# A first, empty turn for TensorE's loop over pairs of tiles

## The chip, the cores and the metric

One core of a Trainium2 chip. The metric is the time of one execution on the device in microseconds, as the median of several runs. Engines: PE (TensorE), DVE (VectorE), ACT (ScalarE), POOL (GpSimd) and SP (SyncE). Each has its own sequencer, which reads instructions, carries out branches and register arithmetic itself, and puts the others into the engine's queue.

## What is computed

One graph attention layer over 8192 nodes of 256 features, with a full 8192 x 8192 adjacency matrix of int32:

```python
h = jnp.maximum(_layernorm(x, axis=-1), 0.0)
# _L0_gnn_ref(inp=h, adj, W1, b1, a1, a2, b2):
h = inp @ W1 + b1
e = jax.nn.leaky_relu((h @ a1)[:, None] + (h @ a2)[None, :] + b2, ALPHA)
attention = jnp.where(adj > 0, e, jnp.float32(-1000000000000.0))
attention = jax.nn.softmax(attention, axis=1)
h_prime = attention @ h
# and the result of the layer is x + jax.nn.elu(h_prime)
```

## The kernel before

**Stages.** First h is computed and kept, together with the two attention numbers of each row. Then the 8192 rows are sorted into 64 tiles of 128 rows by the sign that e can have in them: a list in which e is positive for every neighbour (PLUS alone), a list in which the sign differs (mixed, both kinds), and a list in which e is negative (MINUS alone). `lists[0]` and `lists[1]` are the tile numbers at which the second and the third list begin, known only at run time. For each kind a table in SBUF holds h weighted by the exponential of each column's number, as a high and a low fp16 part. With this the softmax of a tile is a product of a 0/1 matrix, the adjacency, with a table.

**One tile.** POOL gathers the tile's rows of adj by indirect DMA in four quarters (`load_adj`, line 395). DVE makes 0/1 masks in fp8 of each quarter (`make_masks`, line 842; lines 834 and 839 for mixed tiles) and transposes them (`turn`, line 869). TensorE multiplies the transposed masks with the table: `matmuls` issues 128 matmuls, each with its weight load, over 64 chunks of columns and the two parts (line 1151). ACT copies the sums out of PSUM, DVE adds the low part (`tile_sum`), divides and finishes (`numerator`, `result`), and POOL stores the rows. Tiles 2G and 2G + 1 use two sets of PSUM banks and two slots for transposed masks.

**Order on TensorE.** The loop over G calls `even(G * 2)` and `odd(G * 2 + 1)`, printed below. The code of even holds three lists of 128 matmuls one behind the other: PLUS (line 1171, with the last matmul in line 1173 or 1176), MINUS of a mixed tile (line 1178), and MINUS alone (line 1181). A PLUS tile runs the first, and the branch written at line 1172 then jumps over the other two. The code of odd holds three lists too: line 1188, from which the branch of line 1186 jumps over the others, and lines 1194 and 1198. The loop's own arithmetic and branch are at line 1200. All of it is real code that is read from memory: six lists of 128 matmuls with 128 weight loads.

**Waits.** `wait_alone` waits for a semaphore in an instruction of its own (line 288). Where a semaphore is waited for, its count is offset by a credit given at the start (`CREDIT`), so that no waited value is zero or below. TensorE waits for `s_sum` (the sum of the tile two back), `s_tlast` (four transposes a tile, counted up), in mixed tiles also for `s_tfirst`, and it counts `s_mlast` at each tile's end. DVE's first transpose of tile T waits until tile T - 2 is through its matmuls, by `s_mlast`; ACT's copy of a tile waits for that tile's `s_mlast`.

Of the kernel before, what the change touches and what calls it, by code (L numbers as in the profile page):

```python
# [58 lines left out]
TABLE_SHIFT = 8.0 * 0.6931471805599453  # L59
ROUND = 12582912.0  # L60
MIXED, ONE_PLUS, ONE_MINUS = 0, 1, 2
CREDIT = {"s_last": 4, "s_tlast": 4, "s_mlast": 2, "s_mfirst": 1, "s_sum": 2, "s_half": 1,
          "s_low": 2}


def adjacency_attention(nc, x, adj, w1, b1, a1, a2, b2, out):
# [10 lines left out]
    PAIRS = TILES // 2  # L77
# [16 lines left out]
    with ctx:  # L94
# [3 lines left out]
        def sem(name):  # L98
            return ctx.enter_context(nc.semaphore(name))
# [162 lines left out]
        s_low = sem("s_low")  # L262
        s_adj = [sem(f"s_adj{g}") for g in range(QUADS)]
        s_first = sem("s_first")
        s_last = sem("s_last")
        s_psi = sem("s_psi")
        s_tfirst = sem("s_tfirst")
        s_tlast = sem("s_tlast")
        s_mfirst = sem("s_mfirst")
        s_mlast = sem("s_mlast")  # L270
# [4 lines left out]
        s_sum = sem("s_sum")  # L275
# [3 lines left out]
        s_half = sem("s_half")  # L279
# [5 lines left out]
        def wait_alone(eng, semaphore, value):  # L285

            eng.wait_ge(semaphore, value)
            eng.sem_inc(s_passed, 1)
# [11 lines left out]
        def bank_of(b, what):  # L300

            return 1 if what == ONE_MINUS and b == 1 else 0
# [143 lines left out]
        def _(act):  # L446
# [52 lines left out]
            def scale(c, j, m0, o, nth):  # L499
                act.wait_ge(s_low, j + (CREDIT["s_low"] - 1))  # L500
                for k in range(TB):
                    nc.scalar.activation(scaled[:, o, k, 0:F], h32[:, m0 + k, 0:F], ACT.Copy,  # L502
                                         scale=fac_low[:, c, bass.ds(m0 + k, 1)])
                nc.scalar.activation(scaled[:, o, :, F], fac_low[:, c, bass.ds(m0, TB)], ACT.Copy).then_inc(s_sca, 1)
                act.wait_ge(s_sca, nth)
# [33 lines left out]
            def tile(T, b, what):  # L539
                act.wait_ge(s_mlast, T + (1 + CREDIT["s_mlast"]))  # L540
                act.wait_ge(s_sum, T + (CREDIT["s_sum"] - 1))
                first = nc.scalar.activation(parts[:, b, 0, :], acc[b][bank_of(b, what)][HIGH][:, 0:FD], ACT.Copy)  # L542
                if what == MIXED:
                    nc.scalar.activation(parts[:, b, 1, :], acc[b][1][HIGH][:, 0:FD], ACT.Copy,
                                         scale=gamma[:, bass.ds(T, 1)]).then_inc(s_copy, 1)
                else:
                    first.then_inc(s_copy, 1)
                act.wait_ge(s_num, T + 1)
                act.wait_ge(s_half, T + CREDIT["s_half"])
                nc.scalar.activation(ex, parts[:, b, 0, 0:F], ACT.Exp, scale=rden[:, :])  # L550
                nc.scalar.activation(pos, parts[:, b, 0, 0:F], ACT.Relu, scale=rden[:, :]).then_inc(s_elu, 1)  # L551
# [31 lines left out]
        def _(dve):  # L583
# [7 lines left out]
            def link(ins):  # L591
                chain[0] += 1
                ins.then_inc(s_dve, 1)
                dve.wait_ge(s_dve, chain[0])

            for name, semaphore in (("s_last", s_last), ("s_tlast", s_tlast), ("s_sum", s_sum),
                                    ("s_half", s_half), ("s_low", s_low)):
                dve.sem_inc(semaphore, CREDIT[name])
            link(nc.vector.memset(eps_col[:, :], EPS))
            link(nc.vector.memset(zero[:, :], 0.0))  # L600
# [222 lines left out]
            def make_masks(T, g, what, c):  # L823
                dst = masks[:, g, :, :].rearrange("p w e -> p e w")
                src = adj_ring[:, g, :].rearrange("p (e w) -> p e w", e=PACK)
                if c == PLUS or what != MIXED:
                    wait_alone(dve, s_adj[g], T * 16 + 16)
                    wait_alone(dve, s_tlast, T * 4 + (g + 1))
                else:
                    wait_alone(dve, s_tfirst, T * 4 + (g + 1))  # L830
                if what == MIXED:
                    if c == PLUS:

                        nc.vector.scalar_tensor_tensor(out=dst, in0=src, scalar=psi_now[:, g:g + 1],  # L834
                                                       in1=tau[:, :].rearrange("p (e w) -> p e w", e=PACK), op0=ALU.min,
                                                       op1=ALU.is_gt, saturate=False).then_inc(s_first, 1)
                    else:

                        nc.vector.scalar_tensor_tensor(out=dst, in0=src, scalar=0.0, in1=dst, op0=ALU.is_gt,  # L839
                                                       op1=ALU.subtract, saturate=False).then_inc(s_last, 1)  # L840
                else:
                    nc.vector.tensor_scalar(dst, src, 0, None, ALU.is_gt, saturate=False).then_inc(s_last, 1)  # L842

            def slot_free(T, b, what, c, behind):

                if what == MIXED and c == MINUS:
                    dve.wait_ge(s_mlast, T + CREDIT["s_mlast"])
                elif what == MIXED:
# [210 lines left out]
        def _(pe):  # L1059
# [88 lines left out]
            def matmuls(b, where, slot_, c, some):  # L1148
                for k in some:
                    m, a = k // 2, k % 2  # L1150
                    last = nc.tensor.matmul(acc[b][where][a][:, 0:FD], turned[:, slot_, m % PB, :, m // PB],  # L1151
                                            tables[:, c, m, a, 0:FD], start=(m == 0), stop=(m == CH - 1))
                return last
# [3 lines left out]
            def minus_ready(T):  # L1157
                wait_alone(pe, s_low, 2 * STEPS + CREDIT["s_low"])
                wait_alone(pe, s_tlast, T * 4 + (4 + CREDIT["s_tlast"]))

            def even(T):
                pe.wait_ge(s_sum, T + (CREDIT["s_sum"] - 1))
                with pe.If(T < lists[1]):
                    with pe.If(T < lists[0]):
                        wait_alone(pe, s_tlast, T * 4 + (4 + CREDIT["s_tlast"]))
                    with pe.Else():
                        wait_alone(pe, s_tau, 1)
                        wait_alone(pe, s_tfirst, T * 4 + 4)
                    for j in range(STEPS):
                        pe.wait_ge(s_low, j + 1 + CREDIT["s_low"])  # L1170
                        matmuls(0, 0, 0, PLUS, ALL[2 * TB * j:min(2 * TB * (j + 1), 2 * CH - 1)])
                    with pe.If(T < lists[0]):
                        matmuls(0, 0, 0, PLUS, ALL[-1:]).then_inc(s_mlast, 1)
                        pe.sem_inc(s_mfirst, 1)
                    with pe.Else():
                        matmuls(0, 0, 0, PLUS, ALL[-1:]).then_inc(s_mfirst, 1)
                        minus_ready(T)
                        matmuls(0, 1, 1, MINUS, ALL).then_inc(s_mlast, 1)
                with pe.Else():
                    minus_ready(T)  # L1180
                    matmuls(0, 0, 0, MINUS, ALL).then_inc(s_mlast, 1)
                    pe.sem_inc(s_mfirst, 1)

            def odd(T):
                pe.wait_ge(s_sum, T + (CREDIT["s_sum"] - 1))
                with pe.If(T < lists[0]):
                    wait_alone(pe, s_tlast, T * 4 + (4 + CREDIT["s_tlast"]))
                    matmuls(1, 0, 1, PLUS, ALL).then_inc(s_mlast, 1)
                    pe.sem_inc(s_mfirst, 1)
                with pe.Else():  # L1190
                    with pe.If(T < lists[1]):
                        wait_alone(pe, s_tau, 1)
                        wait_alone(pe, s_tfirst, T * 4 + 4)
                        matmuls(1, 0, 0, PLUS, ALL).then_inc(s_mfirst, 1)
                    with pe.Else():
                        pe.sem_inc(s_mfirst, 1)
                    minus_ready(T)
                    matmuls(1, 1, 1, MINUS, ALL).then_inc(s_mlast, 1)

            with pe.Fori(0, PAIRS) as G:  # L1200
                even(G * 2)
                odd(G * 2 + 1)

# [20 lines left out]
```

## Time and profile before

| | us |
|---|---|
| median of 3 runs | 1154.27 (1152.79 to 1156.06) |
| the profiled execution | 1152.22 |
| its span | 1150.5 |
| TensorE matmuls busy | 1056.5 |
| VectorE busy | 806.7 |
| GpSimd busy | 680.4 |
| ScalarE busy | 228.1 |

All times in the rows below are of the profiled execution and count from the start of its span. Matmuls are pipelined: one of 273 ns starts every 110 ns. "Idle before" is what an engine stood still ahead of an instruction, and the name behind it is what ended last before it went on; "issue" means that nothing in the profile was waited for. PEldq is TensorE's sequencer, where branches (COMPARE_BRANCH) and register arithmetic (ALU_OP, FUSED_REGOPS) are recorded; the order below calls the latter ISA. PEclk is the granted clock of TensorE as a share of 2.4 GHz. Queue q8 reads TensorE's instructions.

### The profile page before, as it was taken

To read this page: it belongs to the slowest core of one execution; us is meant where nothing else is said; L and a number is where in the kernel's file an instruction comes from. 1 tells how busy PE (TensorE), PEld (TensorE's weight loads), DVE (VectorE), ACT (ScalarE), POOL (GpSimd) and SP (SyncE) were. 2 spreads that over 40 slices of the span, in tenths; PEclk is the share of its full clock that TensorE was granted. 3 is DMA by queue.
4 is the path that set the end of the run, shared out by engine and by line. 5 is a ranking of instruction groups with operands and counts; after the bars stand their busy time and mean duration, and the time that the engine had idled before them with its cause. 6 is when DMAs were issued, how large, how long until landed. Compare 5 with 4: busy or idle time off the path is not lost.

```text
span 1150.5 us, 26138 instructions
## 1 busy us (share of the span) xinstructions
PE 1056.5 (92%) x9277; PEld 927.4 (81%) x9277; DVE 806.7 (70%) x1348; ACT 228.1 (20%) x528; POOL 680.4 (59%) x673
## 2 busy tenths in 40 slices
PE   6995528899999999999999999999999999799996
PEld 5774427688888888888888888888888888588885
DVE  4777986577777777666667666767676664799763
ACT  3775471232222200000000000000000110000101
POOL 4552226477766667776666666666666663434741
PEclk8997669999999999999999999999999999899998
DMA  9500448688888798888888888888888885233860
GB/s 212 103 1 0 148 148 310 231 307 315 310 318 316 274 359 333 309 317 326 311 310 311 314 314 316 317 325 318 312 327 318 308 310 219 99 136 140 316 263 21
DMA packets 52714, 294.57 MB, mean 256 GB/s; under 512 B 6992, under 2 KB 15824, under 8 KB 19920
## 3 DMA queue, kind: packets, MB, share of 16 engines
q0 software_dynamic: 43008, 285.24, 66.9%
q1 hardware_dynamic: 8832, 8.39, 3.5%
q10 hardware_dynamic: 848, 0.66, 0.2%
q8 instruction: 9, 0.15, 0.1%
q14 instruction: 17, 0.14, 0.0%
HBM read 285.87 MB, written 8.39 MB: 256 GB/s over the span
## 4 chain that ended last, share of the span: by engine, by line
PE 73%; DVE 14%; issue 7%; DMA 2%; DVEq 1%; ACT 1%; POOL 0%; ACTq 0%; SPq 0%; POOLq 0%
PE acc L1151 69%; PE acc L1078 3%; DVE work L839 2%; DMA adj_ring<-in_adj,adj_idx_now 2%; DVE late L606 2%; DVE work L842 2%; DVE work L869 2%; DVE tables L626 1%; DVE work L834 1%; PE acc L1070 1%; DVE tables L751 1%; ACT adj_ring L478 1%; DVE late L612 0%; DVE work L741 0%; DVE tables L798 0%
## 5 line engine op out<-in xcount | busy, mean ns | idle before, releaser
L1151 PE MATMUL acc<-tables,work 128*128 128x257 f16 x8576 | 952.8, 274 | 42.5 <-DVE work L869 38.2
L1151 PEld LDWEIGHTS acc<-tables,work 128*128 128x128 fp8e4 x8576 | 842.9, 98 | 152.3 <-issue 44.2
L395 POOL DMA_INDIRECT adj_ring<-in_adj,adj_idx_now x248 | 346.5, 1397 | 224.5 <-issue 75.0
L842 DVE TENSOR_SCALAR work<-adj_ring 128x2048 fp8e4<-128x2048 int32 x244 | 332.1, 1383 | 66.5 <-issue 51.4
L869 DVE STREAM_TRANSPOSE work<-work 128x512 uint32<-128x512 uint32 x268 | 188.5, 706 | 137.7 <-PE acc L1151 137.7
L406 POOL DMA_INDIRECT out<-late,out_idx_now x64 | 159.9, 2498 | 124.4 <-DVE late L911 123.9
L550 ACT ACTIVATE late<-late,rden 128x256 f32<-128x256 f32 x64 | 32.5, 508 | 492.2 <-DVE late L899 492.2
L542 ACT ACTIVATE late<-acc 128x257 f32<-128x257 f32 x64 | 24.7, 385 | 352.2 <-PE acc L1151 352.0
L400 POOL DMA_INDIRECT late<-in_x,x_idx_now x64 | 63.0, 985 | 19.5 <-issue 18.9
L907 DVE SCALAR_TENSOR_TENSOR late<-late 128x256 f32<-128x256 f32 x64 | 27.2, 425 | 65.6 <-ACT late L551 65.6
L1078 PE MATMUL acc<-adj_ring 128*128 128x258 f32 x256 | 70.0, 398 | 0.0
L368 POOL TENSOR_TENSOR late<-late,tables 128x256 f32<-128x256 f32 x63 | 45.8, 727 | 40.0 <-DVE tables L626 39.5
L502 ACT ACTIVATE scaled<-tables,fac_low 128x256 f32 x128 | 54.3, 495 | 28.0 <-DVE tables L751 25.5
L1078 PEld LDWEIGHTS acc<-adj_ring 128*128 128x128 f32 x256 | 45.5, 198 | 4.8 <-ACT adj_ring L467 0.2
L626 DVE TENSOR_TENSOR tables<-acc,adj_ring 128x258 f32<-128x258 f32 x64 | 27.3, 426 | 31.0 <-PE acc L1078 30.0
L395 POOL DMA_INDIRECT adj_ring<-in_adj,adj_idx x8 | 13.5, 1685 | 54.0 <-DVE adj_idx L789 29.6
L751 DVE SCALAR_TENSOR_TENSOR tables<-tables,scaled 128x1028 f16<-128x1028 f16 (+1 forms) x32 | 39.3, 1231 | 2.8 <-ACT tables L508 2.5
L478 ACT ACTIVATE adj_ring<-tables,late 128x256 f32<-128x256 f32 x64 | 37.7, 590 | 2.3 <-DVE late L621 2.3
L1070 PE MATMUL acc<-work,adj_ring 128*128 128x128 f32 x128 | 25.7, 283 | 12.5 <-ACT adj_ring L478 12.3
L1070 PEld LDWEIGHTS acc<-work,adj_ring 128*128 128x128 f32 x128 | 17.5, 144 | 22.7 <-ACT adj_ring L478 13.8
L834 DVE SCALAR_TENSOR_TENSOR work<-adj_ring,psi_now,tau 128x2048 fp8e4<-128x2048 int32 x12 | 31.5, 2656 | 1.4 <-DVE psi_now L918 1.4
L551 ACT ACTIVATE late<-late,rden 128x256 f32<-128x256 f32 x64 | 31.5, 493 | 0.0
(152 smaller groups left out, 414.1 us busy)
## 6 DMA issues: line engine op xcount, KB each, us to landing
tables<-in_x SPq DMA_DIRECT2D x28, 256.0 KB, 11.1
adj_ring<-in_adj,adj_idx_now POOLq DMA_INDIRECT x248, 7.4
late<-in_x,x_idx_now POOLq DMA_INDIRECT x64, 8.5
out<-late,out_idx_now POOLq DMA_INDIRECT x64, 6.0
tables<-in_x SPq DMA_DIRECT2D x8, 64.0 KB, 3.9
tables<-in_x SPq DMA_DIRECT2D x4, 128.0 KB, 4.2
adj_ring<-in_w ACTq DMA_DIRECT2D x1, 256.0 KB, 3.3
adj_ring<-in_a ACTq DMA_DIRECT2D x2, 128.0 KB, 3.8
```

Source lines behind the costliest of these rows:

```text
L368: nc.gpsimd.tensor_tensor(hsum, hsum, h32[:, m, 0:F], ALU.add).then_inc(s_hs, 1)
L395: nc.gpsimd.indirect_dma_start(adj_ring[:, g, :], None, adj_rows, bass.IndirectOffsetOnAxis(ap=rows, axis=0))\
L400: nc.gpsimd.indirect_dma_start(xt[:, b, :], None, x, bass.IndirectOffsetOnAxis(ap=x_idx_now[:, b:b + 1], axis=0))\
L406: nc.gpsimd.indirect_dma_start(out, bass.IndirectOffsetOnAxis(ap=out_idx_now[:, b:b + 1], axis=0), ot[:, b, :], None)\
L478: nc.scalar.activation(hn[:, c % RING, :], xs[:, c, :], ACT.Relu, scale=rstd[:, u % 2, c - m:c - m + 1], bias=shift[:, u % 2, c - m:c - m ...
L502: nc.scalar.activation(scaled[:, o, k, 0:F], h32[:, m0 + k, 0:F], ACT.Copy, scale=fac_low[:, c, bass.ds(m0 + k, 1)])
L751: nc.vector.scalar_tensor_tensor(out=tables[:, c, bass.ds(m0, TB), LOW, 0:FD], in0=tables[:, c, bass.ds(m0, TB), HIGH, 0:FD], scalar=-LOW_ ...
L842: nc.vector.tensor_scalar(dst, src, 0, None, ALU.is_gt, saturate=False).then_inc(s_last, 1)
L869: nc.vector.transpose(turned[:, where, :, R * g:R * g + R, :].rearrange("p b r e -> p b (r e)").bitcast(U32), masks[:, g, :, :].rearrange( ...
L1070: last = nc.tensor.transpose(bank[k % RING][:, a * P:(a + 1) * P], hn[:, k % RING, a * P:(a + 1) * P], ident)
L1078: last = nc.tensor.matmul(bank[RING + k % RING][:, 0:FE], hnT[:, k % RING, a, :], w1_sb[:, a, :], start=(a == 0), stop=(a == KK - 1))
L1151: last = nc.tensor.matmul(acc[b][where][a][:, 0:FD], turned[:, slot_, m % PB, :, m // PB], tables[:, c, m, a, 0:FD], start=(m == 0), stop= ...
```

## The change

The loop runs from 0 to PAIRS, one turn more. Both calls stand in an If of their own, which is false in turn 0, and the tile numbers are less by two. So turn 0 does no work, and turns 1 to 32 do what turns 0 to 31 did. In turn 0 the waited values would be computed from T = -2 and T = -1; so that they stay at zero or above, the credit of `s_sum` goes from 2 to 3, and `s_tfirst` gets one of 4, added at the start and to each value waited for.

```diff
-CREDIT = {"s_last": 4, "s_tlast": 4, "s_mlast": 2, "s_mfirst": 1, "s_sum": 2, "s_half": 1,
-          "s_low": 2}
+CREDIT = {"s_last": 4, "s_tlast": 4, "s_mlast": 2, "s_mfirst": 1, "s_sum": 3, "s_half": 1,
+          "s_low": 2, "s_tfirst": 4}
...
-                                    ("s_half", s_half), ("s_low", s_low)):
+                                    ("s_half", s_half), ("s_low", s_low), ("s_tfirst", s_tfirst)):
...
-                    wait_alone(dve, s_tfirst, T * 4 + (g + 1))
+                    wait_alone(dve, s_tfirst, T * 4 + (g + 1 + CREDIT["s_tfirst"]))
...
-                        wait_alone(pe, s_tfirst, T * 4 + 4)
+                        wait_alone(pe, s_tfirst, T * 4 + (4 + CREDIT["s_tfirst"]))
...
-            with pe.Fori(0, PAIRS) as G:
-                even(G * 2)
-                odd(G * 2 + 1)
+            with pe.Fori(0, PAIRS + 1) as G:
+                with pe.If(0 < G):
+                    even(G * 2 - 2)
+                with pe.If(0 < G):
+                    odd(G * 2 - 1)
```

TensorE at the head of the loop, the way into an even tile, as a difference (- before, + changed):

```order
 L294 ISA x2
 L1200 UNCONDITIONAL_BRANCH
-L1200 ISA
-L1163 COMPARE_AND_BRANCH [waits s_sum]
+L1201 COMPARE_AND_BRANCH
+L1162 REGISTER_ALU
+L1163 REGISTER_ALU [waits s_sum]
+L1163 COMPARE_AND_BRANCH
 L1164 COMPARE_AND_BRANCH
 L287 ISA
```

One branch is added, two register operations stand in place of one, and the wait for `s_sum` moves from the branch to the operation ahead of it.

TensorE between the last list of even and the first of odd:

```order
 L1151 MATMUL acc<-tables,work 128x257 x127
 L1179 UNCONDITIONAL_BRANCH
-L1185 REGISTER_ALU
-L1186 COMPARE_AND_BRANCH [waits s_sum]
+L1203 COMPARE_AND_BRANCH
+L1185 ISA
+L1186 REGISTER_ALU [waits s_sum]
+L1186 COMPARE_AND_BRANCH
 L287 ISA
 L1151 MATMUL acc<-tables,work 128x257 [waits s_tlast]
```

Here too a branch and a register operation are added. No matmul moves. In turn 0 the branch of line 1201 goes from the head of even's code to that of line 1203, and this one to the loop's end.

## Rows read from the trace of the kernel before

**Rows 1.** The page, busy time, share of the span and instructions of TensorE
```profile
PE 1056.5 (92%) x9277; PEld 927.4 (81%) x9277; DVE 806.7 (70%) x1348; ACT 228.1 (20%) x528; POOL 680.4 (59%) x673
```
**Rows 2.** The chain that ended last, in order of time: start, length, engine
```profile
207.77 733.99 PE acc L1151 x6656
```
**Rows 3.** TensorE's timeline, 160 to 262 us: start, length, instructions, idle before
```profile
165.87 16.36 PE L1151 MATMUL acc<-tables,work 128*128 128x257 f16 x128 [20.30 <-DVE work L869]
186.56 15.91 PE L1151 MATMUL acc<-tables,work 128*128 128x257 f16 x128 [4.34 <-issue]
207.77 54.40 PE L1151 MATMUL acc<-tables,work 128*128 128x257 f16 x478 [5.29 <-DVE work L869]
```
**Rows 4.** DVE's timeline, 176 to 212 us, the transposes and masks in question
```profile
176.30 1.30 DVE L869 STREAM_TRANSPOSE work<-work 128x512 uint32<-128x512 uint32 x2
...
190.43 0.69 DVE L869 STREAM_TRANSPOSE work<-work 128x512 uint32<-128x512 uint32 x1
...
194.85 2.64 DVE L842 TENSOR_SCALAR work<-adj_ring 128x2048 fp8e4<-128x2048 int32 x2
202.51 0.71 DVE L869 STREAM_TRANSPOSE work<-work 128x512 uint32<-128x512 uint32 x1 [5.03 <-PE acc L1151]
...
207.00 0.69 DVE L869 STREAM_TRANSPOSE work<-work 128x512 uint32<-128x512 uint32 x1
```
**Rows 5.** One line's instructions (min/median/max ns): whole span, or about 180.3 and 200.5
```profile
L1172 PEldq COMPARE_BRANCH  x59: 65/169/5762, 180.0 to 1036.8; - x59
...
L1172 PEldq COMPARE_BRANCH  x1: 5762/5762/5762, 180.3 to 180.3; - x1
...
L1186 PEldq COMPARE_BRANCH  x1: 5956/5956/5956, 200.5 to 200.5; - x1
...
L1200 PEldq FUSED_REGOPS  x32: 50/50/50, 147.7 to 1108.7; - x32
...
L1200 PEldq COMPARE_BRANCH  x1: 243/243/243, 206.6 to 206.6; - x1
```
**Rows 6.** DMA queues (packets, MB, share): page; 180.3 to 186.5; 186.5 to 208; after 208
```profile
q8 instruction: 9, 0.15, 0.1%
...
q8 instruction: 1, 0.02, 0.9%
...
q8 instruction: 4, 0.07, 1.1%
...
q0 software_dynamic: 40259, 265.86, 76.1%
q14 instruction: 7, 0.06, 0.0%
```
**Rows 7.** Weight loads of line 1151 in the stretch 200.5 to 207.7 us
```profile
L1151 PEld LDWEIGHTS acc<-tables,work x16: 97/98/98, 200.4 to 202.1; 128*128 128x128 fp8e4 x16
```
**Rows 8.** Busy time of each engine by stretch, then clock, DMA share, GB/s
```profile
186.50:194.00 7.50, 7.44 (x53) 6.00 (x54) 5.87 (x13) 0.91 (x2) 4.57 (x4) 0.77 0.99 351
...
207.80:215.00 7.20, 7.20 (x51) 5.75 (x52) 5.22 (x8) 6.18 (x14) 4.76 (x6) 0.77 0.84 313
```
**Rows 9.** One line's instructions, 235.5 to 237.3 us: from odd to the next even
```profile
L1186 PEldq COMPARE_BRANCH  x1: 174/174/174, 235.8 to 235.8; - x1
...
L1200 PEldq ALU_OP  x1: 36/36/36, 236.0 to 236.0; - x1
L1200 PEldq COMPARE_BRANCH  x1: 216/216/216, 236.1 to 236.1; - x1
...
L1164 PEldq COMPARE_BRANCH  x2: 65/117/169, 236.6 to 237.0; - x2
```
**Rows 10.** POOL's timeline, 186 to 192 us; DMA issues, 165 to 215 us, to landing
```profile
190.41 0.94 POOL L395 DMA_INDIRECT adj_ring<-in_adj,adj_idx_now  x1 [0.69 <-issue]
...
adj_ring<-in_adj,adj_idx_now POOLq DMA_INDIRECT x12, 8.3
```
**Rows 11.** Who waited for whom on TensorE, 900 to 1150 us: total, times, longest
```profile
PE acc L1151 <- DVE work L869: 12.6, 4, 7.9
```

More of the change, by code:

```diff
@@ L1192, in odd @@
                         wait_alone(pe, s_tau, 1)
-                        wait_alone(pe, s_tfirst, T * 4 + 4)
+                        wait_alone(pe, s_tfirst, T * 4 + (4 + CREDIT["s_tfirst"]))
                         matmuls(1, 0, 0, PLUS, ALL).then_inc(s_mfirst, 1)
```

## The prediction, made before the changed kernel was run

> **What bounds the kernel now.** I read the page's head first: TensorE's matmuls are busy 1056.5 of 1150.5 us [rows 1], so only a change that shortens or closes TensorE's idle time, or its slow-clock time, can show. Next the chain that ended last [rows 2]: from 207.77 us it holds 6656 matmuls in 733.99 us without a break. That is 52 tiles of 128 matmuls. So whatever moves the start of tile 2, at 207.77, moves all that follows up to 941.8 us. Then TensorE's own timeline around the first tiles [rows 3]: tile 0 runs 16.36 us from 165.87, tile 1 15.91 us from 186.56, after 4.34 us of idle time, and tile 2 starts at 207.77 after another 5.29 us. After that there is no gap.
>
> The reader should ask of both gaps whether data was late. For tile 1 it was not: its last two transposes start at 176.30 and are over at 177.60 [rows 4], and tile 0 ends at 182.23. The trace names no releaser there ("issue"). For tile 2 the trace names a transpose of DVE, but the order of the code tells that this is a coincidence: the transpose at 207.00 is the last one of tile 3 (it follows the one at 202.51, which waited for tile 1's matmuls). Tile 2's last is the one at 190.43, over at 191.1 [rows 4]. Both tiles lay ready, by 4.6 us and by 11.4 us.
>
> What was late is TensorE's own code. The branch of line 1172 that jumps from the end of even's PLUS list over the two MINUS lists took 5762 ns at 180.3, and that of line 1186, from the end of odd's first list over its other two, took 5956 ns at 200.5; the median of line 1172's 59 branches is 169 ns [rows 5]. Queue q8, on which blocks of 16 KB of instructions are read, had one read while tile 1 was held up and four between 186.5 and 208, and not one in the 942 us after that [rows 6]. Each 5.8 us shows up as only 4.3 and 5.3 us of idle because the branch is carried out while work is still queued: 16 weight loads start after 200.5, the last at 202.1 [rows 7].
>
> The stall costs a second time. After the idle time the granted clock is 0.77 in the first 7.5 us of tile 1 (part of it at 1.2 GHz, the rest at 2.4), and again 0.77 after the second gap [rows 8]. A tile at full clock takes (733.99 - 1.83) / 52 = 14.08 us, where 1.83 is tile 1's excess, 15.91 - 14.08, taken over for tile 2, whose clock row reads alike.
>
> **The change part by part.** (1) The empty turn. With G = 0 each If is false, and its branch goes to exactly the places that the two slow branches went to: the end of even's code and the end of odd's. TensorE reaches the loop at 147.7 and then stands still until tile 0's transposes are there; its first matmul is at 165.87, after 20.3 us of idle time [rows 3, 5]. So the two code waits can be paid in 18 us in which TensorE has nothing to do. Price: 5.76 + 5.96 + two branches and one loop end of some 0.3 us each = 12.6 us, from 147.8 to 160.4, 5 us ahead of the data. The first jump is longer than the old one, since it starts at the head of even and passes its first list too (128 matmuls with their weight loads), and blocks on its way may not have been read yet. If such blocks must be read first, each costs up to another 5.8 us, and two of them end at 172. Bounds for tile 0's start: 165.87 to 172. I take 165.87, since in the trace one read stood between the slow branch at 180.3 and tile 1's start, and no row shows that a passed block is waited for.
>
> (2) The two stalls. Without them tile 1 follows tile 0 at 182.23 and takes 14.08: end 196.3. Tile 2 (data 191.1) ends at 210.4. Before, tile 2 ended at 207.77 + 15.91 = 223.7. The gain is 4.34 + 5.29 + 2 x 1.83 = 13.3 us.
>
> What is late next? Tile 3: its first transpose waits for tile 1's end, now 196.3, and for its masks, made by 197.5 (194.85 + 2.64, [rows 4]). Before, the four transposes were through 5.2 us after the first began (202.51 to 207.69). Its last quarter of adj was issued at 190.41 and lands after 8.3 us, the median, at 198.7 [rows 10]. Even if the last lands at 200, tile 3 is ready at 203, 7 us ahead of 210.4. The DMA engines stay busy near their limit there (0.99 of the time at 351 GB/s, [rows 8]) with transfers whose start the change doesn't touch; from tile 4 on they follow TensorE's pace as before. So nothing new opens a gap, and the whole 13.3 us stays.
>
> (3) The added branch and arithmetic in each real turn. On the way from odd to even the order shows one branch and two register operations in place of one ISA row. That way runs, in a turn without gap, from the branch of line 1186 at 235.8 to that of line 1164 at 237.0 plus 0.17 [rows 9], and about 0.06 us until its first weight load: 1.43 us. The queued work covers 1.70 us from that branch on (200.50 to the next 110 ns place after 202.1 [rows 7]). So 0.27 us are left. Added: a branch not taken, 65 ns and 0.12 us from start to start, and two ALU operations of 36 ns, 0.1 us each from start to start, less the 0.11 us of the ISA row: 0.21 us. It fits, with 0.06 us to spare. The upper bound is a branch as slow as a taken one (216 ns in these rows), which puts it 0.1 us over: 31 turns x 0.1 = 3.1 us. I take 0, since a branch not taken is in the rows (65 ns). The way from even to odd is shorter, as it has no loop end and no second branch on the lists, so nothing shows there. If the cover is gone, each added 0.1 us is 3.1 us.
>
> (4) Where TensorE waits for data, late in the kernel (four starts, 12.6 us of waiting, [rows 11]), the wait for the sum now sits on a register operation ahead of the branch: 0.1 us each, 0.4 us. On DVE and ACT the larger counts add a register operation in front of some waits (36 ns on TensorE, [rows 9]; taken for these engines as well). They matter only in the few tiles where TensorE waits for data; bounds 0 to 0.5 us, and I take 0. Below nothing these can't go: no instruction falls away.
>
> The sum: 13.3 - 0.4 = 12.9 us. The profiled execution took 1152.22, so it would be 1139.3. The median of the runs is 1154.27, 2.05 above it; the forecast for the median is 1154.27 - 12.9 = **1141.4 us**.
>
> **A rule that speaks against the change.** The reads on q8 end at 208 us, although 31 more turns jump through the same code [rows 6], so here the loop's blocks stay in TensorE's instruction store. The Trainium skill, page "Runtime: NRT & Kernel Launch", section "Instruction fetch mechanics", says that the store is a FIFO of 16 KiB blocks, prefetched in sequence, of which a window of two counts, and that a taken branch out of that window waits for a read. By that rule the blocks visited in the empty turn would be gone again and nothing would be gained, which is rival A; for turns 2 to 32 the trace contradicts it.
>
> **The rivals.** (A) *The blocks are dropped.* A jump to a block that isn't the next in sequence may make the sequencer forget what it held. Then the first real turn stalls as before: the two gaps stay, the extra 0.4 us is paid, and the jump back to the loop's head costs a third read, which ends near 166 and is hidden: 1154.7. For it: in the trace every block may have been read in sequence, each once (9 reads in all), so no row shows what a jump over unread blocks leaves behind. Against it: the jump back at 206.6 found the head of the loop in 243 ns [rows 5].
>
> (B) *The cover is too short.* If passed blocks are waited for, tile 0 starts up to 6 us late: 1141.4 + 6 = 1147.4.
>
> (C) *Half of it.* One of the two targets is kept, the other is not: 4.34 + 1.83 = 6.2 or 7.1 us are gained: 1147.6.
>
> (D) *Slower: the store no longer holds the loop.* If the jumps leave the blocks in an order in which one needed block of a turn is always missing, every turn has one branch of 5.8 us, of which 4.3 us and 1.8 us of slow clock are not hidden: 32 x 6.1 = 195 us, 1336 us. It decides as soon as one block is missing per turn. Against it: the loop grows by four instructions, and its six lists alone hold 1536. It would be seen as some 30 more reads on q8. A small form is (A) with tile 0 late as well: 1154.7 + 6 = 1161.
>
> **How the numbers follow.** The forecast 0.66 (1138 to 1145: the sum, its 3.1 us bound, and 1.5 us for a median of three runs that lay 3.3 us apart); B 0.08; C 0.08; A 0.10, of which 0.03 in its small slower form; D 0.05; the rest, 0.03, something that I don't see, split over all. The range 1138 to 1150 takes in the forecast, B and C: 0.82. A run of this kernel can tell 0.3%, 3.5 us, from no change; so faster is below 1150.8: 0.84. Within: 0.07. Slower: 0.09.
>
> **What would show it.** Right: in the new trace lines 1201 and 1203 have one branch each of 5 to 6 us (or more) between 148 and 166, no branch of lines 1172 and 1186 is over 0.3 us, q8 has its reads before 166 and few after, tile 0 starts at 165.9, and matmuls run from there to about 928 without a gap, with no stretch of slow clock after tile 0. Wrong: slow branches again at 180 and 200 (A), a first matmul after 166 (B), a gap of some tens of ns at each even tile (part 3 mis-sized), or reads on q8 that go on (D).

## The result, and the profile after

The changed kernel takes 1159.80 us (median of 20 runs, 1157.26 to 1164.35), the one before 1154.78 (20 runs, 1148.95 to 1157.93) on the same chip: a ratio of 1.0050, with the interval 1.0035 to 1.0064. It is slower, by 5.0 us between the medians. Forecast were 1141.4 us and a range of 1138 to 1150. The profiled execution took 1160.72 us, with a span of 1159.0; before it was 1152.22, with 1150.5. These two lie 8.5 us apart, more than the medians do.

The page's head and the chain answer to [rows 1] and [rows 2]. The matmuls are as many as before and busy 4.8 us longer, and the unbroken run of 6656 matmuls starts at 210.06 instead of 207.77:

```profile
PE 1061.3 (92%) x9277; PEld 928.0 (80%) x9277; DVE 805.4 (69%) x1348; ACT 228.1 (20%) x528; POOL 677.7 (58%) x673
```
```profile
210.06 735.26 PE acc L1151 x6656
```

TensorE's timeline of the first tiles (start, length, instructions, idle time before) answers to [rows 3]. Tile 0 starts on time, but both gaps are there still, 5.25 and 5.62 us where they were 4.34 and 5.29:

```profile
166.28 16.86 PE L1151 MATMUL acc<-tables,work 128*128 128x257 f16 x128 [20.05 <-DVE work L869]
188.39 16.05 PE L1151 MATMUL acc<-tables,work 128*128 128x257 f16 x128 [5.25 <-DVE work L869]
210.06 90.10 PE L1151 MATMUL acc<-tables,work 128*128 128x257 f16 x791 [5.62 <-DVE work L869]
```

The branches, line by line (min/median/max ns), answer to [rows 5]. The empty turn pays its two jumps, over even's code (line 1201) and over odd's (line 1203), 4.0 and 4.9 us, inside TensorE's idle time, and finds the head of the loop at once (235 ns). Then the jumps at the ends of tiles 0 and 1 are slow all the same:

```profile
L1201 PEldq COMPARE_BRANCH  x1: 3977/3977/3977, 148.5 to 148.5; - x1
...
L1203 PEldq COMPARE_BRANCH  x1: 4854/4854/4854, 152.5 to 152.5; - x1
...
L1200 PEldq COMPARE_BRANCH  x1: 235/235/235, 157.5 to 157.5; - x1
...
L1172 PEldq COMPARE_BRANCH  x2: 71/3258/6445, 180.9 to 181.2; - x2
...
L1186 PEldq COMPARE_BRANCH  x2: 68/3022/5977, 188.1 to 202.5; - x2
```

Queue q8 on the page, then in the stretches 148 to 158, 158 to 166, 166 to 188 and 188 to 210 us (packets, MB, share) answers to [rows 6]: 13 reads in place of 9. The empty turn made three. From 166 on there are six, as many as in the kernel before, so the three saved none of them. The one between 158 and 166 falls in 159 to 160.5 us (last line), when the empty turn is over and TensorE has entered tile 0's code. It has no counterpart before: there TensorE entered the same code at 147.7 and made no read until 169. Judged by its place, it fetches the block behind the loop's head, which was there before the empty turn jumped and is no longer:

```profile
q8 instruction: 13, 0.21, 0.1%
...
q8 instruction: 3, 0.05, 2.9%
...
q8 instruction: 1, 0.02, 0.7%
...
q8 instruction: 2, 0.03, 0.5%
...
q8 instruction: 4, 0.07, 1.2%
...
q8 instruction: 1, 0.02, 3.9%
```

So the gain did not come. But the change is slower, not level, and that part sits elsewhere. TensorE's timeline at the end, of after and then of before, shows a later start of the last pair (5.62 us; 3.55 of them are there by the tile at 975, and 2.07 come after it) and a longer run of it (31.13 instead of 28.32 us):

```profile
975.11 14.25 PE L1151 MATMUL acc<-tables,work 128*128 128x257 f16 x128 [1.63 <-DVE work L869]
...
1118.20 31.13 PE L1151 MATMUL acc<-tables,work 128*128 128x257 f16 x256 [4.03 <-DVE work L869]
```
```profile
971.56 14.25 PE L1151 MATMUL acc<-tables,work 128*128 128x257 f16 x128 [1.66 <-DVE work L869]
...
1112.58 28.32 PE L1151 MATMUL acc<-tables,work 128*128 128x257 f16 x256 [2.11 <-DVE work L869]
```

The clock by stretch (length, busy time of PE, PEld, DVE, ACT, POOL, then granted clock, DMA share, GB/s) says why the pair is longer: in its first 5.8 us the clock is 0.50, which is 1.2 GHz throughout, after 4.03 us of idle time. Before it was 1.00 (2.4 GHz) after 2.11 us:

```profile
1118.20:1124.00 5.80, 5.80 (x28) 4.07 (x29) 4.00 (x7) 1.18 (x3) 3.64 (x3) 0.50 0.91 331
```
```profile
1112.60:1118.00 5.40, 5.40 (x50) 4.81 (x51) 3.98 (x7) 1.18 (x3) 3.24 (x3) 1.00 0.92 347
```

The wait before that pair is a wait for VectorE (DVE). Its timeline at that place, of after and then of before, shows the first mask of the last list of tiles. There is no work and no late transfer between the mask and what stands ahead of it ("issue"), only VectorE's own loop control, and this takes 8.82 us where it took 7.08:

```profile
1109.97 2.65 DVE L842 TENSOR_SCALAR work<-adj_ring 128x2048 fp8e4<-128x2048 int32 x2 [8.82 <-issue]
```
```profile
1104.28 2.64 DVE L842 TENSOR_SCALAR work<-adj_ring 128x2048 fp8e4<-128x2048 int32 x2 [7.08 <-issue]
```

What VectorE does there is mostly empty turns: a compare that fails, a jump over the body, a jump back. The loop of line 1047 has five such turns and enters its body in the sixth, where the loop of line 1049 has three more before the mask. The starts of the six turns span 4.1 us (1102.2 to 1106.3) in after and 2.8 us (1098.3 to 1101.1) in before, those of the inner loop's four 2.5 and 1.9 us. First after, then before:

```profile
L1047 DVEq FUSED_REGOPS  x6: 67/67/88, 1102.2 to 1106.3; - x6
...
L1049 DVEq FUSED_REGOPS  x4: 132/136/158, 1106.5 to 1109.0; - x4
```
```profile
L1047 DVEq FUSED_REGOPS  x6: 67/67/88, 1098.3 to 1101.1; - x6
...
L1049 DVEq FUSED_REGOPS  x4: 132/136/158, 1101.4 to 1103.3; - x4
```

The instructions themselves take equally long; the way from one to the next does not. The change doesn't touch these loops. But the larger credits need register operations ahead of some of VectorE's waits, which makes its program 11 instructions longer (1685 to 1696) and moves the loop of line 1047 on by 10 of them.

### The profile page after: what moved, and what is told of

It reads as the page before. It is cut to its first block, busy times and chain, and to the rows that moved or that the text cites. A ratio compares the mean times of both kernels' runs of the same rounds, so it can differ in the third digit from the quotient of the medians.

```text
span 1159.0 us, 26343 instructions
## 1 busy us (share of the span) xinstructions
PE 1061.3 (92%) x9277; PEld 928.0 (80%) x9277; DVE 805.4 (69%) x1348; ACT 228.1 (20%) x528; POOL 677.7 (58%) x673
## 4 chain that ended last, share of the span: by engine, by line
PE 73%; DVE 15%; issue 7%; DMA 2%; DVEq 1%; ACT 1%; POOL 0%; ACTq 0%; SPq 0%; POOLq 0%
PE acc L1151 69%; PE acc L1078 2%; DVE work L839 2%; DMA adj_ring<-in_adj,adj_idx_now 2%; DVE late L606 2%; DVE work L842 2%; DVE work L869 1%; DVE work L834 1%; DVE tables L626 1%; PE acc L1070 1%; DVE tables L751 1%; ACT adj_ring L478 1%; PE acc L1138 0%; DVE late L612 0%; DVE work L741 0%
## 5 line engine op out<-in xcount | busy, mean ns | idle before, releaser
L395 POOL DMA_INDIRECT adj_ring<-in_adj,adj_idx_now x248 | 342.0, 1379 | 232.3 <-issue 75.7
L550 ACT ACTIVATE late<-late,rden 128x256 f32<-128x256 f32 x64 | 32.5, 508 | 489.3 <-DVE late L899 489.3
L887 DVE SCALAR_TENSOR_TENSOR late<-acc,late 128x257 f32<-128x257 f32 x61 | 23.9, 392 | 13.3 <-ACT late L542 13.3
```

Source lines behind the costliest of these rows:

```text
L395: nc.gpsimd.indirect_dma_start(adj_ring[:, g, :], None, adj_rows, bass.IndirectOffsetOnAxis(ap=rows, axis=0))\
```

## The experiments

Ten kernels were run. Times are medians, each beside the kernel before on the same chip.

### Taking the change apart

Two kernels: the credits alone, and everything except the empty turn.

```
-CREDIT = {..., "s_sum": 2, ...}
+CREDIT = {..., "s_sum": 3, ..., "s_tfirst": 4}
```
```
-            with pe.Fori(0, PAIRS + 1) as G:
+            with pe.Fori(1, PAIRS + 1) as G:
```

The first is the kernel before with the change's credits and its own loop; the second is the change with its loop begun at 1, where each `0 < G` holds and no branch is left of it.

> Only the changed credits (s_sum 3, s_tfirst 4) are in; TensorE's loop is that of before, without an empty turn. Theory 1: the 5 us that the change costs lie on TensorE (a longer branch in the first real turn, its slow-clock time, added control), the credits cost nothing: ratio to before 1.000 within 0.002, about 1154.8 us, slow branches of 5.8 and 6.0 us at 180 and 200 us as before. Theory 2: the larger counts put register operations in front of waits of DVE and ACT, and these cost in the mixed tiles: 1158 to 1160 us, with longer gaps of TensorE after 990 us.

> The changed kernel with its loop from 1 instead of 0: no empty turn, both Ifs always true (the build drops them), credits and tile arithmetic as changed. Theory 1 (the cost is that of the empty turn): 1154.8 to 1155.5 us, slow branches 5.8 and 6.0 us, four reads less on q8. Theory 2 (credits and arithmetic cost): 1158 to 1160 us.

Measured, beside 1154.94: the credits alone 1160.11 us (ratio 1.0036, 1.0019 to 1.0054), everything except the empty turn 1159.33 (1.0033, 1.0017 to 1.0049). The whole change stood at 1159.80. So the credits alone cost as much as the change, and the empty turn with its two branches is worth nothing measurable in either direction.

### An empty turn that reads the code in order

The empty turn of the change jumps over code that has never been read: the two MINUS lists of even, and two more lists of odd. The next kernel's empty turn passes through the code in steps instead, so that each jump should reach no further than the next unread block. Four of the six lists are cut into two halves, each under its own condition (`second` is the other half, with the semaphore's count at its end); even's MINUS alone and odd's first list are still passed in one jump each. The longest step passes 64 matmuls of one list and the 128 of MINUS alone.

```
+    def part(G, run):
+        with pe.If(0 < G):
+            run()
...
+    def halves(G, b, where, slot_, c, semaphore=None):
+        part(G, lambda: matmuls(b, where, slot_, c, ALL[:CH]))
...
+        part(G, second)
...
-                        matmuls(0, 1, 1, MINUS, ALL).then_inc(s_mlast, 1)
+                        halves(G, 0, 1, 1, MINUS, s_mlast)
```

The other way to the same end has no empty turn: a first loop with the PLUS lists alone, whose code has nothing to jump over, and then the old loop for the rest. Its credits are those of before.

```
-    with pe.Fori(0, PAIRS) as G:
+    with pe.Fori(0, lists[0] // 2) as G:
...
+            matmuls(1, 0, 1, PLUS, ALL).then_inc(s_mlast, 1)
+        pe.sem_inc(s_mfirst, 1)
+    with pe.Fori(lists[0] // 2, PAIRS) as G:
         even(G * 2)
         odd(G * 2 + 1)
```

> The empty turn walks through the code instead of jumping over it: each list is cut in halves of 64 matmuls, each half passed over in the empty turn by a branch of its own, so that no jump passes more than about 260 instructions and each lands in the block read last or the one after it. Theory S: the store keeps what it reads in sequence and loses what a jump over unread blocks fetched. Then turn 1 has no slow branch; six blocks at 3 to 4 us each end between 166 and 174 us, tile 0 starts 0 to 8 us late and the time is 1142 to 1150 us. Theory F: what is read in an empty turn is gone on the return to the head, whatever the order: slow branches of about 6 us again at tile 1 and tile 2, 1158 to 1165 us.

> No empty turn. The pairs of PLUS tiles get a loop of their own (up to lists[0] // 2) that holds only two lists of 128 matmuls and no branch but its own; a second loop with the code of before runs the rest. Nothing in the first loop jumps over unread code. If the two slow branches are what costs, TensorE runs tiles 0, 1 and 2 without a gap, 13 us are gained, and the cold code of the second loop falls where TensorE waits for DVE anyway (7.9 us at 986): 1140 to 1146 us. If code reading were not the cause of the gaps (data late after all), they would stay: 1154 us.

Measured, beside 1154.94: the walking turn 1145.58 us (0.9913, 0.9892 to 0.9935), the two loops 1141.04 (0.9874, 0.9854 to 0.9895). Both gaps are gone in both. The code of the second of the two loops is read late: six of that kernel's 11 reads lie after 965 us, around a wait for data of 8.16 us. These are TensorE's timelines, first of the walking turn, then of the two loops:

```profile
166.87 133.38 PE L1151 MATMUL acc<-tables,work 128*128 128x257 f16 x1194 [21.17 <-DVE tables L751]
```
```profile
167.63 132.53 PE L1151 MATMUL acc<-tables,work 128*128 128x257 f16 x1181 [19.78 <-DVE work L869]
```

In the kernel with the walking turn q8 has its six reads between 148 and 166 us, and none from then on:

```profile
q8 instruction: 6, 0.10, 2.3%
```

So the blocks can be fetched ahead in the idle time, and they stay, if they are read in order. The 13.3 us of the prediction's sum are there to be had: 1154.94 - 1141.04 = 13.9 us.

### What makes a block go

Two empty turns in a row, both of the change's kind, ask whether the jumps' targets are lost at once:

```
-    with pe.Fori(0, PAIRS + 1) as G:
-        with pe.If(0 < G):
+    with pe.Fori(0, PAIRS + 2) as G:
+        with pe.If(1 < G):
```

> The changed kernel with two empty turns in place of one (credits larger by as much). Theory 'blocks fetched over a jump are lost': the branches over the passed blocks cost 4-5 us each in the first empty turn (about 148 and 152 us) and again 4-6 us each in the second, which ends at about 167-168 us, so tile 0 starts 1-3 us later than 166; then L1172 and L1186 slow again at tiles 1 and 2 (6 us each). Rival 'they stay, and something else is read at tiles 1 and 2': the second turn's branches take 0.2 us each and tile 0 starts at 166. One look only; the time itself is not the question (about 1160).

The theory that a block reached over a gap is lost fell here. In the second turn both jumps found their targets at once:

```profile
L1201 PEldq COMPARE_BRANCH  x1: 221/221/221, 158.5 to 158.5; - x1
...
L1203 PEldq COMPARE_BRANCH  x1: 208/208/208, 158.8 to 158.8; - x1
```

Yet at the ends of tiles 0 and 1 lines 1172 and 1186 had one branch of 6.5 and one of 6.4 us again:

```profile
L1172 PEldq COMPARE_BRANCH  x2: 71/3302/6534, 181.3 to 181.6; - x2
...
L1186 PEldq COMPARE_BRANCH  x2: 68/3240/6412, 188.6 to 203.3; - x2
```

Something between 159 and 181 us takes the blocks away. No read was made in the second turn; the next one came at 160, when TensorE had entered tile 0's code. Two candidates were left: that tile 0's walk reads a block that the jump had skipped, or tile 0's work itself. Two more kernels tell them apart. In the first, a jumping empty turn is followed by a walking one. In the second, the empty turn walks through even's code and jumps over odd's.

```
+            with pe.Fori(0, PAIRS + 2) as G:
+                with pe.If(0 < G):
+                    even(G, G * 2 - 4)
+                with pe.If(0 < G):
+                    odd(G, G * 2 - 3)
```
```
+            with pe.Fori(0, PAIRS + 1) as G:
+                even(G, G * 2 - 2)
+                with pe.If(0 < G):
+                    odd(G * 2 - 1)
```

In the first, even and odd are cut into halves whose conditions are `1 < G`, so the turn of G = 0 jumps and that of G = 1 walks. In the second only even is cut, with `0 < G`.

> Two empty turns of different kinds ahead of the work (credits of the kernel with two empty turns): the first jumps over both tiles' code as the change does, the second walks through the code in halves of lists, so that it also reads the blocks that the first jumped over. The run with two jumping turns showed that the second finds its targets in 0.2 us, yet tile 0's end does not find them after one skipped block was read at 170.7. Theory 'reading a skipped block gives up what was read beyond it': in the walking turn every block is read again, four or five slow branches of 2 to 4 us each (some 13 to 16 us in all), among them the one to tile 1's code; q8 shows about 4 reads in the jumping turn and 6 more in the walking one, none after tile 0. Rival 'the work of tile 0 itself (its 128 matmuls, the time that passes) gives them up': the walking turn reads only the two or three skipped blocks, its jumps to tile 1's code and to the loop's end take 0.2 us. Either way no stall at tiles 1 and 2. Tile 0 starts late, near 180 us by the first and 172 by the second. One look only.

> One empty turn that walks through the even tile's code in halves of lists up to the start of the odd tile's, and then jumps over the odd tile's code as the change does (the changed credits, VectorE's code where the change has it). Theory 'a skipped block costs what lies beyond it': the stall after tile 0 (L1172 of the change, 5.9 us) is gone, the one after tile 1 (6 us, the jump to the loop's end) is there again; half of the 13-14 us that the walking turn gained over 1160: 1152 to 1154. Rival 'the blocks stay once a jump has reached them': both stalls gone, 1145-1147. Rival 'all must be walked': both there, 1159-1160.

The first took no stall at tiles 1 and 2; tile 0 starts at 182.66. It has 13 reads on q8 like the change, where a walking turn alone has 9. Three belong to the jumping turn, and seven follow: the walk read every block again, the one behind the loop's head as well, although the jumping turn had just read three. TensorE's timeline, q8 in 148 to 158, 158 to 182 and 182 to 211 us, then the walking turn's branches (line 1162 is the step over a half of a list, line 1207 a jump inside odd):

```profile
182.66 117.54 PE L1151 MATMUL acc<-tables,work 128*128 128x257 f16 x1051 [36.04 <-issue]
...
q8 instruction: 3, 0.05, 2.9%
...
q8 instruction: 6, 0.10, 1.9%
...
q8 instruction: 1, 0.02, 0.2%
...
L1162 PEldq COMPARE_BRANCH  x7: 208/2542/5163, 158.6 to 180.7; - x7
...
L1207 PEldq COMPARE_BRANCH  x3: 66/174/3352, 169.4 to 210.7; - x3
```

The 5163 ns are the step to odd's code, which the jumping turn had reached, and which the second turn of the kernel with two jumping turns had found in 0.2 us. No matmul ran in between. So the work of tile 0 is not needed for it, and of the two candidates the reading of a skipped block remains: it gives up what had been read beyond it. This rests on one execution of each of the two kernels. That it is this read which does it, and not just any read after the jump back, they can't tell apart, as the first reads after it are always of skipped blocks or of the one behind the head.

The second says the same from the other side, and is timed: 1150.74 us beside 1155.43 (0.9948, 0.9927 to 0.9968), 4.7 us faster, where the walking turn through both tiles gained 9.4 with the same credits. It came out 1.3 us below the range expected for it. The stall between tiles 0 and 1 is gone, and only the one behind tile 1 is left. TensorE's timeline, and the branch at odd's end:

```profile
169.02 31.18 PE L1151 MATMUL acc<-tables,work 128*128 128x257 f16 x256 [20.02 <-DVE work L869]
204.14 96.09 PE L1151 MATMUL acc<-tables,work 128*128 128x257 f16 x872 [3.94 <-issue]
```
```profile
L1208 PEldq COMPARE_BRANCH  x1: 4372/4372/4372, 198.2 to 198.2; - x1
```

### The five microseconds of the credits

Is it what the credits do, or where they put VectorE's code? VectorE has a branch for inputs with few PLUS tiles, which these inputs jump over. Waits written there are never carried out; they only move what follows. Two waits make one instruction.

```
-                pair(1)
+                pair(1); [dve.wait_ge(s_tau, 1) for _ in range(22)]
```

Three kernels: the one before moved by 11 instructions (22 waits), the change moved by a further 105 (210 waits), and the walking turn moved by a further 105.

> The kernel before, with TensorE's program and all credits untouched. In VectorE's branch for lists[0] < STEPS, which these inputs jump over, 22 more waits are written (11 instructions, none executed), so all of VectorE's code behind it lies 11 instructions further on, as far as the changed credits had moved its last loop (lines 1047 to 1050). Theory 'place of the code': the loop's jumps now cost what they cost with the changed credits; the idle time of VectorE before its first L842 of the last list rises from 7.08 to 8.8 us, TensorE's wait before the last pair from 2.1 to 3.2-4.0 us, the time from 1154.9 to 1158-1160. Rival 'the credits themselves' (the waits' values or the register operations executed cost the time): 7.08 us and 1154.9 within 1 us.

> The changed kernel, with 210 waits (105 instructions) written into the same branch that is jumped over. VectorE's last loop then lies wholly past the place that it straddled by the theory 'place of the code': its idle time before the first L842 of the last list falls from 8.8 back to about 7.1 us, and the time from 1159.8 to 1154-1156, the time of the kernel before, since the empty turn itself gains nothing (slow branches again at L1172 and L1186 near 181 and 202 us). Rival 'the credits themselves': 8.8 us and 1159-1160.

> The empty turn that walks through the code in order (1145.6), with the same 210 waits in the branch that is jumped over. Place of the code: idle time of VectorE before the last list's first L842 back to about 7.1 us, and the time down by 4 to 5 us to 1141-1142, level with the kernel of two loops (1141.0). Rival 'the credits themselves': 1145-1146 as before.

Measured, beside 1156.64:

```
                                     us        ratio, interval             DVE idle  last pair: wait, length
before                             1156.64                                 7.08      2.11  28.32
before, moved by 11                1160.24   1.0031 (1.0016 to 1.0046)     8.84      3.15  28.32
the change, moved by 105           1156.79   0.9998 (0.9981 to 1.0016)     7.08      2.02  29.99
walking turn, moved by 105         1143.58   0.9886 (0.9863 to 0.9909)     7.08      1.84  28.32
```

The idle times are from one profile of each; VectorE's row in the kernel of before moved by 11, and in the change moved by 105:

```profile
1106.09 2.65 DVE L842 TENSOR_SCALAR work<-adj_ring 128x2048 fp8e4<-128x2048 int32 x2 [8.84 <-issue]
```
```profile
1108.45 2.65 DVE L842 TENSOR_SCALAR work<-adj_ring 128x2048 fp8e4<-128x2048 int32 x2 [7.08 <-issue]
```

Eleven instructions that never run make the kernel before 3.6 us slower (1.9 to 5.3). The change, with its credits and all their register operations, is level with before once the loop lies elsewhere (within 0.2%). So the credits themselves cost nothing measurable; the place of VectorE's code costs the time. Why one place is slower than another no run shows.

How 1.74 us of control become 3.6 to 5 us is shown in part. From the end of the unbroken matmuls to the start of the last pair the profiles of kernels with the loop in its old place, or moved by the further 105, have 142.2 to 142.8 us (four kernels). The other eight have 143.7 to 146.4; in six of them the loop lies 10 or 11 instructions on, in the two with two empty turns 29. The medians, 142.6 and 144.3, are 1.7 us apart, as far as the control alone. And the last pair took 28.32 us where TensorE had waited up to 2.11 us before it, with one exception (29.99), but between 29.7 and 31.2 us, part of it at 1.2 GHz, in five of the eight that had waited 3.15 to 4.03 us. Whether that pair starts at the slow clock varies among runs, and its share of the median isn't settled by one profile of each.

## Why the prediction was wrong, point by point

**What bounds the kernel** was read rightly: both gaps are waits for TensorE's own code, with the tiles ready. Two kernels that fetch the code otherwise lost both gaps.

**(1) The empty turn: the step that failed.** It said that the two code waits can be paid in the idle time before tile 0. They were paid there (3977 and 4854 ns, forecast 5.8 and 6.0, done by 157.7, forecast 160.4), and tile 0 started at 166.28, forecast 165.87. What failed is the assumption beneath it, that a block once read stays for the turn that needs it. It does when the blocks are read in order, and it did between two jumping turns; it does not once a block that was skipped is read. So none of the 13.3 us came. The remark that no row shows what a jump over unread blocks leaves behind was right, and it stood under rival A with a chance of 0.10. The evidence set against A, that the jump back found the loop's head in 243 ns, also holds in the changed kernel (235 ns), and it decided nothing: the head lies ahead of the gap. Rival A had the effect right, but not how it comes about: the jump itself did not lose its targets, and no read was made for the loop's head. The working also spoke of blocks on the way that might have to be read and made them a matter of time only (rival B). They were the matter itself: the next tile's first skipped block undoes the empty turn.

**(2) The two stalls, 13.3 us**: right as a size. Two loops gave 13.9 us (12.1 to 16.9 by the ratio's interval, 1154.94 x 0.0105 to 0.0146), the walking turn with VectorE's loop out of the way 13.1 (10.5 to 15.8). TensorE ran without a gap from tile 0 on. But such a walk can end late: in the profile of that last kernel one of its steps took 5.4 us, and tile 0 started only at 172.40.

**(3) The added branch and arithmetic, 0 us**: nothing clear of noise. The unbroken run of 52 tiles is 735.26 us, against 733.99. To its end, two tiles further (6912 matmuls), the run takes 762.8 to 763.4 us in the three kernels with the change's loop and jumping turns, and 761.8 to 763.0 in four without an empty turn. So it is at most some 1 us, below the bound of 3.1, and the change with VectorE's loop moved is level with before.

**(4) The late starts and the register operations, 0.4 us and 0 to 0.5: the term that was mis-sized.** It priced the added operations by the time to carry them out. That is nothing measurable. Their price is that they move VectorE's last loop by 10 instructions: 3.6 us (1.9 to 5.3) by the kernel that only moves it. This mechanism was not among the rivals, and it put the result above rival A's 1154.7. With it A stands at 1154.7 + 3.6 = 1158.3 (1156.6 to 1160.0), and 1159.80 was measured. The 0.4 us for the late starts cannot be told apart in these runs. The small slower form of A, 1161, is near the measured time but has the wrong cause: tile 0 was not late by 6 us.

**The rule against the change.** Queue q8 made its six reads again, as the rule quoted in the prediction would have it (the Trainium skill, "Runtime: NRT & Kernel Launch", section "Instruction fetch mechanics"). Its mechanism is not what the runs show, though: with a window of two blocks, the second jumping turn could not find odd's code, the loop's end and the loop's head in 0.21 to 0.24 us each, nor could the change run 949 us from 210 on without a read. The measurement decides: as far as these runs go, what counts is whether a skipped block is read later.

## What to carry to other kernels

If an engine waits for code at its first turn of a loop, look for idle time ahead of it, but warm the code up in the order of its addresses, one step per block, or lay the code out so that the first turns have nothing to jump over. The latter needs no empty turn; it gained 13.9 us and the walk, with VectorE's loop moved, 13.1, which their intervals don't tell apart. After such an edit compare the control time of loops that the edit doesn't touch, on every engine: if a wait of "issue" has changed, move that engine's code by some unexecuted instructions before explaining it by anything else.

## What the runs showed that was not expected

- In these runs TensorE's store acts neither as a window of two blocks nor simply as a set of recent ones. Blocks read over a gap are found while nothing in the gap is read (208 and 221 ns in a second empty turn) and are read again afterwards (5163 ns with no work in between). The jump also seems to cost the block behind the one it starts from (the read at 159 to 160.5 us in the change), here in idle time.
- A jump to code that must be read has no fixed price: 1.9 to 3.3 us in one profile of a walking turn and 2.5 to 5.4 in another, 4.0 and 4.9 in the change's empty turn, 4.4 to 6.7 at the ends of tiles 0 and 1. What sets it was not looked into.
- On VectorE a loop of failing compares costs 0.56 us a turn in one place and 0.82 in another 10 instructions on ((1101.1 - 1098.3) / 5 and (1106.3 - 1102.2) / 5, five turns each). Every turn is slower there (0.7 to 1.1 us from start to start, against 0.5 to 0.6), not only the first. The idle time around it was 7.08 us in the four profiles with the loop in its old place or moved by the further 105, and 8.82 to 8.84 in the eight others, 10, 11 or 29 instructions on. Another queue of instruction reads, q14, has one read in 1100 to 1108 us in the change, inside that loop, and none at the same place (1096 to 1106) before. That the loop lies across a border between blocks there fits this, but was not tested further than by moving it.
